# One recommender forward pass on one core: another order of the last tile, W2 behind five pieces, and one field of the last tile but one fetched row by row from ScalarE

**Profiler page.** The page is one execution under the profiler, slowest core; times in us unless marked ns, Lnnn a source line. Parts: engine busy times, 40 slices in busy tenths (PEclk is TensorE's granted clock), DMA queues, the critical chain, the costliest instruction groups (busy, mean ns, idle before and its releaser), DMA issues.

```text
span 459.1 us, 15457 instructions
## 1 busy us (share of the span) xinstructions
PE 427.1 (93%) x5620; PEld 369.8 (81%) x5620; DVE 376.3 (82%) x639; ACT 238.1 (52%) x546; POOL 335.3 (73%) x357
## 2 busy tenths in 40 slices
PE   0589599999999999999999999999999999999977
PEld 0257489889898888989898898888889888888966
DVE  6989899887889978878988787998879798877722
ACT  1766745447183544718354471736438163652813
POOL 5777777777777777777777777777777777777770
PEclk9769979999999999999999999999999999999999
DMA  6966431211111111011112011120111111111100
GB/s 208 344 197 185 131 97 16 39 16 16 26 17 38 15 26 15 14 37 14 27 16 37 14 14 25 16 37 14 25 14 16 26 14 26 14 14 16 15 15 3
DMA packets 25451, 21.23 MB, mean 46 GB/s; under 512 B 9954, under 2 KB 24252, under 8 KB 25276
## 3 DMA queue, kind: packets, MB, share of 16 engines
q1 hardware_dynamic: 13740, 14.56, 10.5%
q0 software_dynamic: 11296, 5.99, 9.9%
q10 hardware_dynamic: 368, 0.16, 0.1%
HBM read 20.65 MB, written 0.02 MB: 45 GB/s over the span
## 4 chain that ended last, share of the span: by engine, by line
POOL 71%; issue 23%; PE 3%; DMA 1%; DVE 0%; POOLq 0%; ACT 0%; ACTq 0%; DVEq 0%
POOL rows L447 71%; PE pw L854 1%; DMA rows<-in_table,fslot 1%; DMA fbase<-in_field_base 0%; PE pf L937 0%; PE pt L866 0%; PE pt L810 0%; POOLq L135 0%; PE pw L847 0%; DVE scaled L674 0%; PE pf L931 0%; ACT h L1124 0%; PE pt L818 0%; ACT xt L1052 0%; PE pt L847 0%
## 5 line engine op out<-in xcount | busy, mean ns | idle before, releaser
L447 POOL DMA_INDIRECT rows<-in_table,fslot x353 | 335.1, 949 | 111.9 <-issue 108.4
L835 PE MATMUL pf<-own_high,q_hot 128*128 128x462 f32 x301 | 114.8, 381 | 0.0
L836 PE MATMUL pf<-own_rest,q_hot 128*128 128x462 f32 x301 | 112.2, 373 | 0.0
L999 ACT ACTIVATE weight<-pw 128x784 f32<-128x784 f32 x128 | 103.2, 870 | 5.3 <-PE pw L798 3.3
L898 PE MATMUL pt<-xt,w_sb 128*128 128x128 f32 x840 | 97.8, 277 | 0.4 <-ACT xt L1067 0.4
L898 PEld LDWEIGHTS pt<-xt,w_sb 128*128 128x128 f32 x840 | 94.9, 192 | 1.2 <-ACT xt L1067 0.6
L557 DVE TENSOR_TENSOR lo_hot<-lo,beside 128x2048 bf16<-128x2048 bf16 x64 | 77.8, 1216 | 0.0
L606 DVE TENSOR_TENSOR q_hot<-q_row,beside 128x896 fp32r<-128x896 f16 x43 | 46.5, 1082 | 23.3 <-PE pf L836 23.3
L835 PEld LDWEIGHTS pf<-own_high,q_hot 128*128 128x128 f32 x301 | 56.7, 188 | 9.1 <-issue 2.8
L836 PEld LDWEIGHTS pf<-own_rest,q_hot 128*128 128x128 f32 x301 | 56.7, 188 | 6.0
L621 DVE TENSOR_REDUCE rows<-picked 128x33 f32<-128x462 f32 x58 | 59.1, 1019 | 2.0
(11 more groups left out here) (133 smaller groups left out, 431.5 us busy)
## 6 DMA issues: line engine op xcount, KB each, us to landing
sp_rows<-in_table SPq DMA_DIRECT2D x640, 0.1 KB
rows<-in_table,fslot POOLq DMA_INDIRECT x353, 2.3
piece<-in_own_table SPq DMA_DIRECT2D x10, 231.0 KB
q_row<-q_rows SPq DMA_DIRECT2D x14, 128.0 KB
xt<-in_own_table SPq DMA_DIRECT2D x7, 231.0 KB
w_sb<-in_w SPq DMA_DIRECT2D x1, 1536.0 KB
h<-in_own_table SPq DMA_DIRECT2D x6, 231.0 KB, 3.8
weight<-in_video_t SPq DMA_DIRECT2D x1, 1024.0 KB, 4.8
```

The source lines that it names most:

```text
L447: pool.indirect_dma_start(out=rows[s][:, f, :], out_offset=None, in_=table, in_offset=bass.IndirectOffsetOnAxis(ap=fslot[s][:, f:f + 1], a ...
L835: nc.tensor.matmul(cand_p[k], hot[:, j, :], own_high[k][:, j, :], start=(j == 0), stop=False)
L836: last = nc.tensor.matmul(cand_p[k], hot[:, j, :], own_rest[k][:, j, :], start=False, stop=(j == JS - 1))
L999: nc.scalar.activation(weight[:, :, first_item:first_item + n * GI].rearrange("p h (n i) -> p i h n", i=GI), pw[:, 2 * half:2 * half + 2, ...
```

**Timings so far.**

| | before |
|---|---|
| median of three times | 463.94 us (461.12 to 463.99) |
| profiled execution: its time, its span | 460.91 us, 459.1 us |
| TensorE matmul (PE) busy | 427.1 us, 93% |
| TensorE weight load (PEld) busy | 369.8 us, 81% |
| VectorE (DVE) busy | 376.3 us, 82% |
| GpSimd (POOL) busy | 335.3 us, 73% |
| ScalarE (ACT) busy | 238.1 us, 52% |
| gathers of GpSimd (line 447) | 353, 949 ns each; 108.4 us idle before them that nothing in the profile explains ("issue") |
| chain that ended last, share of the span | GpSimd 71%, issue 23%, TensorE 3%, DMA 1% |
| longest wait of TensorE in the first tile | 6.5 us, for VectorE's `hi_part` (line 560) |
| granted TensorE clock, mean | 0.978 |

**Reference program.**

```python
emb = second_tables[f_idx, idx] * Xv[:, :, None]
fm_first_order = first_tables[f_idx, idx] * Xv
sum_emb = jnp.sum(emb, axis=1)
fm_second_order = 0.5 * (sum_emb * sum_emb - jnp.sum(emb * emb, axis=1))
title_emb = jnp.sum(title_table[title_feature] * title_value[:, :, None], axis=1)
video_emb = video_feature @ video_W.T + video_b
deep_emb = jnp.concatenate([emb.reshape(B, F * E), title_emb, video_emb], axis=1)
x = jax.nn.relu(deep_emb @ W1 + b1)
x = jax.nn.relu(x @ W2 + b2)
total = jnp.sum(fm_first_order, axis=1) + jnp.sum(fm_second_order, axis=1) + jnp.sum(x, axis=1) + bias[0]
```

**Patch.** In the last part of the kernel the title's matmuls are no longer split by the first transposes of the last tile; the second layer of the last tile but one, the fold, all transposes and the first layer follow the title, the first layer of share 0 in one piece. VectorE looks up the third own field before the shares, and ScalarE copies the title ahead of shares 0 and 1. W2, b2 and the bias get a semaphore of their own and are loaded after five more pieces of the own table. Field 21 of the last tile but one is no longer gathered by GpSimd: ScalarE issues 128 loads of one row each, eight or sixteen in each of tiles 1 to 13, and copies them into place.

```diff
@@ -65,6 +65,10 @@
 SP_STEPS = TILES - 3
 PER_STEP = 48
+ACT_TILE = TILES - 2
+ACT_ROWS = [(t, 2 if t in (3, 6, 9) else 1) for t in range(1, ACT_TILE)]
+ROW_TILES = SP_TILES + [ACT_TILE]
 HALF = P // 2
 AT_ONCE = 8
...
@@ -110,7 +113,7 @@
 def gathered_of(t):
-    return [f for f in range(F) if (f < G or f - G not in own_of(t)) and not (t in SP_TILES and f == SP_FIELD)]
+    return [f for f in range(F) if (f < G or f - G not in own_of(t)) and not (t in ROW_TILES and f == SP_FIELD)]
 def share_fields(a, b):
...
@@ -388,10 +395,7 @@
             sp.dma_start(w1_sb[0:FREST, KB - 1, :], w1[(KB - 1) * P:F * E, :]).then_inc(weights_loaded, 16)
             sp.dma_start(w1_sb[TITLE, KB - 1, :], w1[F * E:(F + 1) * E, :]).then_inc(weights_loaded, 16)
             sp.dma_start(w1_sb[VIDEO, KB - 1, :], w1[(F + 1) * E:(F + 2) * E, :]).then_inc(weights_loaded, 16)
-            sp.dma_start(w2_sb[:], w2.rearrange("(k p) n -> p k n", p=P)).then_inc(weights_loaded, 16)
             sp.dma_start(b1_sb[:], b1).then_inc(weights_loaded, 16)
-            sp.dma_start(b2_sb[:], b2.to_broadcast([P, H2])).then_inc(weights_loaded, 16)
-            sp.dma_start(bias_sb[:], bias.to_broadcast([P, 1])).then_inc(weights_loaded, 16)
             def reload_words(p):
@@ -407,7 +411,12 @@
             sp.wait_ge(q_written, 16)
             load_q(2, 0)
             reload_words(1)
-            for n in range(EARLY, len(PIECES)):
+            for n in range(EARLY, EARLY + LATE_SLOTS):
+                load_piece(n)
+            sp.dma_start(w2_sb[:], w2.rearrange("(k p) n -> p k n", p=P)).then_inc(second_loaded, 16)
+            sp.dma_start(b2_sb[:], b2.to_broadcast([P, H2])).then_inc(second_loaded, 16)
+            sp.dma_start(bias_sb[:], bias.to_broadcast([P, 1])).then_inc(second_loaded, 16)
+            for n in range(EARLY + LATE_SLOTS, len(PIECES)):
                 load_piece(n)
             def load_rows(first, last):
...
@@ -624,7 +633,7 @@
             def second_bias(t, sums, summed, count):
                 if t == 0:
-                    dve.wait_ge(weights_loaded, WEIGHTS)
+                    dve.wait_ge(second_loaded, SECOND)
                 dve.wait_ge(summed, count)
                 dve.wait_ge(deep_ready, t + 1)
                 nc.vector.tensor_tensor(h2[:], b2_sb[:], sums, ALU.add).then_inc(h2_biased, 1)
@@ -635,6 +644,8 @@
                 dve.wait_ge(gathered[s], 16 * gathered_into(t))
                 if t in SP_TILES:
                     dve.wait_ge(rows_taken, SP_TILES.index(t) + 1)
+                if t == ACT_TILE:
+                    dve.wait_ge(act_taken, 1)
                 if t > 0:
                     dve.wait_ge(looked_up, looked_up_ahead(t + 1) + 1)
@@ -662,8 +673,6 @@
                 for n, (a, b) in enumerate(SHARES):
                     f, g = a * FPB, min(b * FPB, F)
                     if n == 1:
-                        look_up(t, s, OWN - 2)
                         dve.wait_ge(looked_up, looked_up_ahead(t) + OWN)
                     if n == 2:
                         second_bias(t - 1, ph2, h2_summed, t)
@@ -765,11 +774,12 @@
             own_one_hots(TILES - 1, 1, 2)
             look_up(TILES - 1, 1, 0)
             one_hots(PAIRS - 1, 1, [3])
-            look_up(TILES - 1, 1, 1)
+            for k in range(1, OWN - 1):
+                look_up(TILES - 1, 1, k)
             last_fields()
             dve.wait_ge(squared, TILES + 2)
-            dve.wait_ge(weights_loaded, WEIGHTS)
+            dve.wait_ge(second_loaded, SECOND)
             nc.vector.tensor_tensor(sum_of_sq[:, TILES - 1:TILES], sum_of_sq[:, TILES - 1:TILES], early_squares[:],
                                     ALU.add).then_inc(total_step, 1)
             dve.wait_ge(total_step, 2)
@@ -847,17 +857,24 @@
                     last = nc.tensor.transpose(share_pt[n][0:w, k - a, :], scaled[1][:, P * k:P * k + w], ident[:])
                 last.then_inc(share_transposed, 1)
-            def share_first_layer(blocks, end=False):
+            def share_first_layer(n):
                 for m in range(KH):
-                    for k in blocks:
+                    if n == 0:
+                        pe.wait_ge(share_xt_ready, 1 if m < 2 else 2)
+                    elif m == 0:
+                        pe.wait_ge(share_xt_ready, n + 1)
+                    for k in range(*SHARES[n]):
                         last = nc.tensor.matmul(last_ph1[m], w1_sb[:, k, m * P:(m + 1) * P], xt[1][:, k, :],
-                                                start=(k == 0), stop=end)
-                    if end:
+                                                start=(k == 0), stop=(n == len(SHARES) - 1))
+                    if n == len(SHARES) - 1:
                         last.then_inc(last_h1_summed, 1)
             def second_layer(t, s):
+                if isinstance(t, int) and t == 0:
+                    pe.wait_ge(second_loaded, SECOND)
                 pe.wait_ge(h1_ready, t + 1)
                 if 2 in own_of(t + 1):
@@ -905,33 +922,26 @@
                 for k in (2, 3):
                     if k in own:
                         candidates(t + 1, k)
-                title(t + 1, TITLE_STAGES[0])
-                if before_last:
-                    share_transposes(0)
-                title(t + 1, TITLE_STAGES[1])
-                if before_last:
-                    share_transposes(1)
-                    second_layer(t, s)
-                    pe.wait_ge(share_xt_ready, 2)
+                title(t + 1, range(HI))
             def last_tile():
                 s = 1
-                share_first_layer(range(0, FPB // 2))
+                second_layer(TILES - 2, 1 - s)
                 fold_title(TILES - 1)
-                share_first_layer(range(FPB // 2, FPB))
+                share_transposes(0)
+                share_transposes(1)
+                share_first_layer(0)
                 pe.wait_ge(title_ready, TILES)
                 share_transposes(2)
-                for n, (a, b) in enumerate(SHARES[1:], 1):
-                    if n == len(SHARES) - 1:
-                        nc.tensor.matmul(last_ph2, ident[:], b2_sb[:], start=True, stop=False)
-                        share_transposes(n)
-                    pe.wait_ge(share_xt_ready, n + 1)
-                    share_first_layer(range(a, b), end=(n == len(SHARES) - 1))
+                share_first_layer(1)
+                nc.tensor.matmul(last_ph2, ident[:], b2_sb[:], start=True, stop=False)
+                share_transposes(3)
+                share_first_layer(2)
+                share_first_layer(3)
                 for k in range(KH):
                     pe.wait_ge(last_h1_ready, k + 1)
                     last = nc.tensor.matmul(last_ph2, h1[s][:, k, :], w2_sb[:, k, :], start=False,
@@ -1035,6 +1045,29 @@
                 act.wait_ge(apart_ready, JS * turn(t, 1))
                 nc.scalar.activation(q_hot[1][:], q_hot[1][:], ACT.Relu, bias=1.0,
                                      scale=-1.0).then_inc(q_hot_ready[1], 1)
+            def load_rows(t):
+                first = AT_ONCE * sum(n for u, n in ACT_ROWS if u < t)
+                last = first + AT_ONCE * sum(n for u, n in ACT_ROWS if u == t)
+                own_field = table[SP_FIELD * V:(SP_FIELD + 1) * V, :]
+                for p in range(first, last, AT_ONCE):
+                    if p == 0:
+                        act.wait_ge(sp_slots_ready, 1)
+                    h, c = 2 * ROW_TILES.index(ACT_TILE) + p // HALF, p % HALF
+                    _, slots = nc.values_load_multi_w_load_instructions(
+                        sp_slots[h:h + 1, c:c + AT_ONCE], engines=[mybir.EngineType.Activation], min_val=0, max_val=V - 1,
+                        skip_runtime_bounds_check_because="the row's number is clamped when it is made")
+                    for k, slot in enumerate(slots):
+                        act.dma_start(act_rows[p + k:p + k + 1, :], own_field[bass.ds(slot, 1), :]
+                                      ).then_inc(act_loaded, 16)
+            def take_own_rows(t):
+                act.wait_ge(act_loaded, P * 16)
+                act.wait_ge(scaled_ready, t - 1)
+                nc.scalar.activation(rows[t % 2][:, SP_FIELD, :], act_rows[:], ACT.Copy).then_inc(act_taken, 1)
             def take_rows(t):
@@ -1090,13 +1123,14 @@
                 high_parts(6, 10)
                 weights(t + 1, 3)
                 high_parts(10, 2 * JS)
+                load_rows(t)
                 if t == TILES - 2:
-                    copy_share(0)
-                    copy_share(1)
                     nc.scalar.activation(xt[1][VIDEO, KB - 1, :], video_emb[VIDEO_OF[1], PAIRS - 1, :], ACT.Copy)
                     title_groups(t + 1)
                     title(t + 1, 1)
+                    copy_share(0)
+                    copy_share(1)
                 else:
                     title_groups(t + 1)
@@ -1162,6 +1196,8 @@
                 tile(t)
                 if t + 1 in SP_TILES:
```

(15 more changed lines are left out.)

**After the run.** The edit saved 1.0% of the run time.

The kernel after the change takes 458.42 us (median of seven times, 457.26 to 459.17), the kernel before 462.72 us (seven times, 461.12 to 464.75). The ratio is 0.9895, with a 95% interval from 0.9873 to 0.9917, so the change saves about 4.9 us (3.8 to 5.9) by the ratio; the two medians lie 4.3 us apart. By the two profiled spans it saves only 459.1 - 456.4 = 2.7 us, which is a question in itself.

What follows compares the result with a forecast made beforehand. TensorE was taken to bound the kernel where the change acts; its steps summed to a last block starting near 451.1 instead of 453.47 us, about 2.4 us earlier. The likeliest time was 461.2 us, range 457.8 to 463.8 us.

Steps and rivals of the forecast that it cites:

- The step that failed: TensorE before the last tile's first transposes: 2.98 us idle, to be filled by half the title (1.72) and second layer (1.89).
- The sum along TensorE: From title to last block on TensorE: the block starts near 451.1 instead of 453.47 us, the end about 2.4 us earlier.
- The new wait for ScalarE's copy: TensorE after the fold and transposes, at 443.9 us: waits about 0.5 us for the copy of share 0, to 444.4.
- The first layer of share 0: TensorE after the copy of share 0: two times 1.95 us, from 444.4 to 448.4 us.
- The saved gather: GpSimd's chain: later gathers come 1.26 us earlier, so scaling ends near 441.0 us, before TensorE needs it; no earlier tile moves.
- What was said to count for nothing: W2 comes long before first use; ScalarE's row loads (2.8 us for eight, 5.7 for sixteen) fit before a 6.8 us wait.
- the forecast's way to a slower kernel: Row batches overrun ScalarE's wait, holding TensorE 0.5 us or more in thirteen tiles: about 469 us; slower by over 1%, 0.08.

**Why the prediction was right, and too small.**

The prediction was 461.2 us with a range from 457.8 to 463.8, and "within 1%" as the likeliest case with a chance of 0.7; the kernel takes 458.42 us, ratio 0.9895, just beyond that line, a case given 0.22. The way and the place were right; the gain of 4.9 us is twice the 2.4 us that it had summed. That the time still lies in the range, 0.6 us above its lower end, is owed to the width of the range: the mechanism that makes up the larger part of the difference was not in it.

**The main cause.** Before the change TensorE stood idle for 2.9 to 3.0 us in the middle of the last title, waiting for the first gathered share of the last tile, and this hole was paid twice: once as idle time, and in most executions again as a granted clock at its half level (1.2 in place of 2.4 GHz) for the work behind it. The new order puts the rest of the title and a second layer into the hole and so ends both. That order alone made the kernel 4.1 us faster (ratio 0.9911, 0.9892 to 0.9930). The half clock by itself was priced by filling the hole with 20 useless transposes, which won none of the idle time back: 1.9 us faster (ratio 0.9959, 0.9940 to 0.9977), and in its trace the clock behind the hole stays at 1.00.

**The step that failed.** The prediction set the hole's price at its idle time, 2.98 us, and took the lengths of the work behind it from one trace, where the clock stayed at 1.00 behind the hole. A second trace of the unchanged kernel, with a hole of 2.91 us, shows that work at half clock: 3.20 us instead of 1.72 us for the second half of the title. So the term left out of the sum is the clock, 1.5 us in that row and 1.9 us by the filled hole. The Trainium skill's page "TensorE: Matmul & The Clock Gate" (Part 1, the HAM clock gate) says that this gate sets the clock to one of these two levels, that activity lifts it to the upper one, and that the point of that change varies from run to run. The traces agree on the levels, with 0.50 in a stretch from 443.0 to 444.3 us of the second trace; and here too executions differ, with the clock kept behind 2.98 us of idle time in one and lost behind 2.91 us in another.

**The sum along TensorE** was nearly right. From the start of the title to the end of the span it gave 18.9 us (451.1 - 437.8, and then 459.1 - 453.47 unchanged), where before it took 21.3; the trace after shows 456.4 - 438.17 = 18.2 us. The new wait for ScalarE's copy was put at 0.5 us and is 0.58. The first layer of share 0 was put at twice 1.95 us and starts 448.41 - 444.73 = 3.68 us before what follows it, since such rows overlap at their ends. So the end gained 3.1 us at full clock, where 2.4 were forecast. The stated 461.2 us lies 2.7 us below the 463.94 us known then, 0.3 us more than that sum, for which no reason was given.

**The saved gather** (field 21 of the last tile but one, loaded row by row by ScalarE) was said to bring the scaling forward so that TensorE would not wait for it. In the trace after it does not wait. With the new order alone the trace has a wait of 0.53 us there, but in that execution a gather took 3.84 us to land where the other traces show 2.34 to 2.48 us, so what the saved gather adds is not shown by it. By the ratios the row loads and the later W2 together add about 0.7 us to the order (4.9 against 4.1, each inside the other's interval, so not clear of the noise). In the old order the row loads alone gained 2.5 us (ratio 0.9947, 0.9928 to 0.9965), not only the 1.3 us by which the hole shrank (2.98 to 1.66 us): the clock behind the shorter hole stayed at 1.00 in the trace, and the mean clocks below say the same of all six executions. The two parts do not add up, 4.1 + 2.5 against 4.9, since both remove the same hole.

**What was said to count for nothing** did: W2 loaded behind five pieces alone gave a ratio of 1.0001 (0.9981 to 1.0021), and ScalarE's row loads ended before its wait for the title did. That issuing a row could cost ScalarE twice what it costs SyncE, the forecast's way to a slower kernel, did not come about: 0.40 to 0.44 us in batches of eight and 0.47 to 0.49 in batches of sixteen, against 0.35. But a batch of sixteen took 7.47 to 7.84 us where the forecast had 5.7, and the longest ended 0.18 us before the wait did, so there is little room left.

**Why two profiles showed 2.7 us and the medians 4.3.** The profiled execution of the kernel before was one that kept its clock. The time from tile 14's transposes to the end of the span removes the drift of the earlier tiles:

| kernel | hole on TensorE, us | clock behind it | to the end, us | ratio measured |
|---|---|---|---|---|
| before, first trace | 2.98 | 1.00 | 36.5 | |
| before, second trace | 2.91 | 0.56 | 37.9 | 0.9998 |
| only W2 loaded later | 2.91 | 0.57 | 38.0 | 1.0001 |
| only the hole filled with useless work | 0.64 | 1.00 | 36.4 | 0.9959 |
| only the row loads | 1.66 | 1.00 | 35.0 | 0.9947 |
| only the new order | none | 1.00 | 34.0 | 0.9911 |
| whole change | none | 1.00 | 33.3 | 0.9895 |

Against 37.9 us the whole change is 4.6 us shorter, the order 3.9, the row loads 2.9, the filled hole 1.5; the ratios say 4.9, 4.1, 2.5 and 1.9 us. That most executions of the kernel before are of the kind of the second trace is read from their mean clocks and not from a trace of each. The traces that kept the clock behind the hole, or had no hole, have a mean of 0.978 or 0.993, and the two that lost it 0.989. (The step from 0.978 to 0.993 is another stretch, from 20 to 30 us, at 0.50 in the first trace of the kernel before and at 1.00 in the second.) Of 33 executions of the kernel before, timed beside the experiments, 6 have 0.978 or 0.993, and the other 27 other values, 0.974 and 0.989 above all. Of the 19 of the whole change, the order alone and the row loads alone, every one has 0.977, 0.978, 0.992 or 0.993, and so have 11 of the 12 with the filled hole.

The times agree with this reading. The 6 took 462.12 us in the median and the 27 took 463.37. Against the 6 the order alone, with 459.16 us, is 3.0 us faster, so of its 4.1 us about 3 are the idle time and the shorter path and about 1 is the clock. Beside the filled hole 3 of 17 executions of the kernel before have such a mean clock; they took 461.92 us in the median, the other 14 took 464.10, and the filled hole 461.72: against executions that keep their clock (three only) it gained 0.2 us, so nearly all that it gained was the clock. By these ways the price of the clock comes out between 1.2 and 2.2 us; the executions with 0.985, with 464.31 to 465.28 us among the slowest, have no trace, and where they lost more clock is open.

**What to carry to other kernels.**

A wait of TensorE of about 3 us in a stream that is otherwise full can cost more than its length, since the work behind it may run at half clock; look at the granted clock and at the length of the same rows behind the wait, and in more than one trace, because one execution may show it and the next may not. Where such a wait cannot be filled with useful work, cheap work without use can pay, as 2.4 us of it did here (1.9 us faster). When two parts of a change remove the same wait, their gains measured alone do not add up.

**What the runs showed of the hardware that was not expected.**

- The clock behind a hole of nearly the same length was 1.00 in one execution (2.98 us) and 0.56 and 0.57 over the next 3.9 us in two others (2.91 us each); behind 1.66 us it was 1.00. In the second trace of the kernel before it fell only after TensorE had been at work again for about 0.5 us.
- The earlier tiles are not quite paced by TensorE alone. From tile 0's transposes to tile 14's the traces took 378.5 us (before, second trace), 379.3 (before, first), 379.9 (whole change) and 381.5 us (order alone); in the last of these TensorE waited up to 0.67 us for scalings that had waited up to 2.49 us for gathers. That spread between executions is not the change's, and what makes the gathers land later was not tried.
- One gather in the trace of the new order alone took 3.84 us from its start to its landing, where the same step took 2.34 to 2.48 us in five other traces.
